# One program for a stack of attention stages, with the single head's context products in the second wide layer

### What does this kernel compute?

```python
x = grouped_attention(x, ctx, mask)          # 32 heads of 8, layer norm behind it
for i in (1, 2):                             # two wide layers: 16 heads of 128, one learned key more
    h = layer_norm(x, ln_scale[i], ln_offset[i])
    x = x + softmax(q(h) @ k(ctx).T / sqrt(128)) @ v(ctx) @ wo[i] + bo[i]
h = layer_norm(x, ln_mlp_scale, ln_mlp_offset)
x = x + gelu(h @ w_fc1 + b_fc1) @ w_fc2 + b_fc2
q, k, v = x @ w_q.T, ctx @ w_k.T, ctx @ w_v.T # single head
x = x + alpha * softmax(q @ k.T / sqrt(256)) @ v @ w_o.T
# latent attention: queries x, keys and values from ctx and x, 16 heads of 16
o = latent_attention(x, concat(ctx, x), mask) @ out_w + out_b + x
o = o * rsqrt(mean(o * o) + 1e-6) * postnorm_w
out = gelu(o @ mlp_w1 + mlp_b1) @ mlp_w2 + mlp_b2 + x
```

### What does the change do?

All stages stand in one block, so that engines meet only at the semaphores of single results. Norms add epsilon as the bias of the square root; the MLP's norm turns X tile by tile and ScalarE and VectorE each scale a half. The single head's key projection and its join go into the first heads of the second wide layer, in place of six unread products at its start; its value projection comes in two halves in the last heads, and the value join behind the layer. The single head adds and turns X tile by tile. The latent attention's values of the context are made in its third step and no longer in the single head. Output projection and second norm work on transposed tiles, with the sum of squares as a product with a matrix of 1/256. The wide layers' output bias is split into two rounded parts, on GpSimd. The later weights are loaded beside groups 1 to 9 of the wide layers and no longer beside groups 11 and 12. Numbers of unread products change.

```diff
-        nc.vector.tensor_scalar(ms[:, :], var, self.eps, None, ALU.add).then_inc(self.var_ready, 1)
...
+    def second_chunk(self, dve):
+        dve.wait_ge(self.transposed, KC * (self.round + 1))
+        self.nc.vector.tensor_scalar(self.hT[:, 1, :], self.ps[:, 1, 0:S], self.scale[:, 1:2], self.offset[:, 1:2],
+                                     ALU.mult, ALU.add).then_inc(self.hT_done, 1)
     def tensor(self, pe):
...
     def tensor(self, pe):
-        for c in range(KC):
-            for t in range(self.nt):
-                if c == 0:
-                    pe.wait_ge(self.tile_normed, t + 1)
+        for t in range(NT):
+            pe.wait_ge(self.tile_normed, NT * self.round + t + 1)
+            for c in range(KC):
                 ins = self.nc.tensor.transpose(self.ps[:, c, t * P:(t + 1) * P], self.xn[:, t, c * P:(c + 1) * P],
                                                self.ident)
-            ins.then_inc(self.transposed, 1)
+                if t == NT - 1:
+                    ins.then_inc(self.transposed, 1)
     def scalar(self, act):
...
-        nc.scalar.activation(self.sd[:, :], self.ms[:, :], ACT.Sqrt).then_inc(self.sd_ready, 1)
+        act.wait_ge(self.var_ready, self.round + 1)
+        nc.scalar.activation(self.sd[:, :], self.mv[:, :, 1], ACT.Sqrt, bias=self.eps).then_inc(self.sd_ready, 1)
...
             return
         table()
+        act.wait_ge(self.transposed, KC * self.round + 1)
+        scaled(self.hT[:, 0, :], 0).then_inc(self.hT_done, 1)
...
+class ProjectedRms:
...
+    def tensor(self, pe):
+        for d in range(KC):
+            pe.wait_ge(self.ready, d + 1)
+            for c in range(KC):
+                ins = self.nc.tensor.matmul(self.ps[:, c, 0:P], self.wo[:, d, c * P:(c + 1) * P], self.inT[:, d, :],
+                                            start=(d == 0), stop=(d == KC - 1))
+                if d == KC - 1:
+                    ins.then_inc(self.projected, 1)
+        unread(self.nc, 3, self.ps_sum, self.ident)
+        pe.wait_ge(self.share_ready, 1)
         for c in range(KC):
-            act.wait_ge(self.transposed, c + 1)
-            scaled(self.hT[:, c, :], c).then_inc(self.hT_ready, 1)
+            pe.wait_ge(self.squared, c + 1)
+            ins = self.nc.tensor.matmul(self.ps_sum[:, 0:P], self.share[:, :], self.squares[:, c, :], start=(c == 0),
+                                        stop=(c == KC - 1))
+        ins.then_inc(self.summed, 1)
+    def scalar(self, act):
+        self.nc.scalar.activation(self.unused[:, 0:1], self.ident[:, 0:1], ACT.Sqrt)
+        act.wait_ge(self.summed, 1)
+        self.nc.scalar.activation(self.sd[:, :], self.ps_sum[:, 0:P], ACT.Sqrt, bias=self.eps
+                                  ).then_inc(self.sd_ready, 1)
+        self.nc.scalar.activation(self.unused[:, 1:2], self.ident[:, 0:1], self.next_func)
+    def vector(self, dve):
+        nc = self.nc
+        for c in range(KC):
+            dve.wait_ge(self.projected, c + 1)
+            nc.vector.scalar_tensor_tensor(out=self.x[:, c, :], in0=self.ps[:, c, 0:P], scalar=self.bo[:, c:c + 1],
+                                           in1=self.residualT[:, c, 0:P], op0=ALU.add, op1=ALU.add
+                                           ).then_inc(self.added, 1)
+            dve.wait_ge(self.added, c + 1)
+            nc.vector.tensor_tensor(self.squares[:, c, :], self.x[:, c, :], self.x[:, c, :], ALU.mult
+                                    ).then_inc(self.squared, 1)
+        dve.wait_ge(self.sd_ready, 1)
+        nc.vector.reciprocal(self.rstd[:, :], self.sd[:, :]).then_inc(self.rstd_ready, 1)
+        dve.wait_ge(self.rstd_ready, 1)
+        for c in range(KC):
+            nc.vector.scalar_tensor_tensor(out=self.hT[:, c, :], in0=self.x[:, c, :], scalar=self.scale[:, c:c + 1],
+                                           in1=self.rstd[:, :], op0=ALU.mult, op1=ALU.mult).then_inc(self.hT_done, 1)
...
+    JOBS = [("k", 0, 0, T0, "dve", -2), ("q", 0, 0, T1, "dve", -2), ("ks", 0, 0, C0, "dve", -2),
+            ("qs", 0, 0, C1, "both", -2), ("ks", 0, 1, S2, "act", -2), ("ks", 0, 2, S3, "dve", -2),
+            ("k", 1, 0, T0, "dve", -2), ("q", 1, 0, T1, "dve", -2), ("ks", 0, 3, C0, "act", -1),
+            ("qs", 1, 0, C1, "both", -1), ("ks", 1, 0, C0, "act", 0), ("ks", 1, 1, C1, "act", 0),
+            ("v", 1, 0, C0, "dve", 1), ("ks", 1, 2, C1, "act", 1), ("v", 0, 0, C0, "dve", 2),
+            ("ks", 1, 3, C1, "act", 2)]
...
+class MLP:
...
+    def tensor(self, pe, fills):
+        nc, w, RING, LAG, nt = self.nc, self.w, self.RING, self.LAG, self.nt
+        tokens = nt * P
+        unread(nc, fills[0], self.psH[:, 0], self.normed.ident)
+        self.normed.tensor(pe)
+        unread(nc, fills[1], self.psH[:, 0], self.normed.ident)
+        pe.wait_ge(w.w1_in, 16)
+        pe.wait_ge(w.w2_in, 16)
+        pe.wait_ge(*self.normed.hT_ready(KC))
+        for f in range(FC + LAG):
...
+        dve.wait_ge(self.addend_ready, 1)
+        for t in range(nt):
+            dve.wait_ge(self.done, t + 1)
+            nc.vector.tensor_tensor(self.target[:, t, :], self.psO[t][:, 0:D], self.addend[:, t, :], ALU.add
+                                    ).then_inc(self.added, 1)
...
+    def split_bias(self, pool):
+        nc, s = self.nc, self.s
+        pool.wait_ge(self.bo_in, 32)
+        nc.gpsimd.memset(self.ones[:, :].bitcast(F32), 1.0).then_inc(s.bo_split, 1)
+        nc.gpsimd.tensor_copy(self.bo_parts[:, 0], self.bo).then_inc(s.bo_split, 1)
+        pool.wait_ge(s.bo_split, 2)
+        nc.gpsimd.tensor_tensor(self.bo_parts[:, 1], self.bo, self.bo_parts[:, 0].bitcast(F32), ALU.subtract
+                                ).then_inc(s.bo_split, 1)
...
+            if p == 0:
+                self.split_bias(pool)
...
         def output(g):
             if g % PAIRS == 0:
                 layer = g // PAIRS
-                pe.wait_ge(self.bo_in, 32)
-                nc.tensor.matmul(psO, self.ones, self.bo[:, layer * D:(layer + 1) * D].unsqueeze(1)
-                                 .broadcast_to([1, NT, D]), start=True, stop=False)
+                if layer == 1:
+                    pe.wait_ge(self.single.left_ready, 1)
+                pe.wait_ge(s.bo_split, 3)
+                for part in range(2):
+                    nc.tensor.matmul(psO, self.ones[:, :], self.bo_parts[:, part, layer * D:(layer + 1) * D].unsqueeze(1)
...
         for layer in range(2):
             h0 = H * layer
             self.normed[layer].tensor(pe)
-            fill(self.FILL, h0)
+            if layer == 0:
+                fill(self.FILL, h0)
+            else:
+                self.single.keys(pe, psQ, 0)
             first_queries(h0)
+            if layer == 1:
+                self.single.keys(pe, psQ, 1)
             for i in range(H + 2):
                 if i == 1:
                     score(h0 + 1, (0,))
+                    if layer == 1:
+                        pe.wait_ge(self.single.copied, 1)
                     queries_and_keys(h0 + 3)
                     score(h0 + 1, (1,))
+                elif layer == 1 and i == 2:
+                    score(h0 + 2, (0,))
+                    pe.wait_ge(s.qk_lo, self.lowered("q", h0 + 2))
+                    self.single.join_keys(pe, psO, 0)
+                    score(h0 + 2, (1,))
                 elif i < H:
                     score(h0 + i)
                 if i == 0:
                     third_queries(h0 + 2)
                 if 4 <= i + 2 < H:
                     queries_and_keys(h0 + i + 2)
+                if layer == 1 and i == 3:
+                    self.single.join_keys(pe, psO, 1)
+                if layer == 1 and i >= H - 1 and i <= H:
+                    pe.wait_ge(s.v_taken, w.ALL)
+                    self.single.values(pe, psV, i - (H - 1))
                 if 1 <= i <= H:
                     turn(h0 + i - 1)
                 for h in self.keys_at(layer, i):
...
                     context(h0 + i - 2)
                 for g in self.values_at(layer, i):
                     values(g)
-                if layer == 1 and i == H - 1:
-                    pe.wait_ge(s.qk_lo, self.lowered("qk", h0 + H - 1))
-                    self.single.keys(pe, psQ)
-                if layer == 1 and i == H:
-                    pe.wait_ge(s.v_taken, w.ALL)
-                    self.single.values(pe, psV)
                 for p in self.output_at(i):
                     output(PAIRS * layer + p)
             if layer == 0:
                 for g in self.first_values(1):
                     values(g)
-        unread(nc, 4, psS[:, 0], self.ident)
+        self.single.join_values(pe, self.banks[:, 5:7])
...
+class SingleHead:
...
+        for t in range(NT):
+            pe.wait_ge(self.x_added, t + 1)
+            turn_x(t)
+        for t in range(NT):
+            pe.wait_ge((self.first_copied, self.second_copied)[t], 1)
+            for c in range(KC):
```

(157 more changed lines are left out.)

1136 lines of the change are left out of this document (499 added, 637 removed).

### What did one profiled run look like?

One profiled execution on the slowest core, in us unless ns is written; L12 is line 12 of the kernel. 1 busy time (PEld: TensorE's weight loads), 2 busy tenths in 40 slices (PEclk: granted clock), 3 DMA queues, 4 the chain that ended last, 5 costly groups with the idle time before them and its releaser, 6 DMA issues. The chain is left out here.

```text
span 318.0 us, 6747 instructions; the slowest of 8 cores (315.9 to 318.0 us)
## 1 busy us (share of the span) xinstructions
PE 288.7 (91%) x2364; PEld 257.9 (81%) x2364; DVE 211.7 (67%) x578; ACT 199.0 (63%) x538; POOL 152.7 (48%) x198
## 2 busy tenths in 40 slices
PE   7889998988999999999889999979998997988776
PEld 7667776777989999999777999979987876765575
DVE  0499999488877877875787787768541034879330
ACT  8599999456666676664667567656443251587262
POOL 8365960756866778877166687373600022000000
PEclk9999999999999999999999999999999999999999
DMA  5799368045765777675446756991300001500000
GB/s 143 172 351 313 122 190 240 27 142 151 187 177 182 224 185 181 208 215 155 146 92 221 203 132 161 324 308 51 134 1 2 0 0 28 238 0 2 2 1 16
DMA packets 10514, 44.75 MB, mean 141 GB/s; under 512 B 1137, under 2 KB 2161, under 8 KB 9202
## 3 DMA queue, kind: packets, MB, share of 16 engines
q1 hardware_dynamic: 7890, 30.17, 31.4%
q0 software_dynamic: 2448, 13.63, 15.3%
q10 hardware_dynamic: 144, 0.52, 0.6%
HBM read 44.19 MB, written 0.13 MB: 139 GB/s over the span
## 5 line engine op out<-in xcount | busy, mean ns | idle before, releaser
L1808 ACT ACTIVATE banks<-banks,wide_nmax 128x257 f32<-128x257 f32 x64 | 28.4, 444 | 43.1 <-DVE wide_nmax L1898 43.1
L1402 POOL TENSOR_TENSOR wide_qkv<-wide_qkv_full,wide_qkv 128x768 fp32r<-128x768 f32 x22 | 40.0, 1845 | 3.1 <-DMA wide_qkv<-in_qkv 2.9
L1561 POOL TENSOR_TENSOR shared<-wide_v_full,shared 128x512 fp32r<-128x512 f32 x16 | 20.6, 1290 | 29.2 <-ACT shared L1801 29.2
L1687 PE MATMUL banks<-shared 128*128 128x258 f32 x192 | 29.8, 286 | 4.3 <-DVE wide_Pr L1908 2.6
L980 ACT ACTIVATE gqa_Sm<-gqa_Sm,gqa_nmax 128x256 f32<-128x256 f32 x64 | 31.9, 503 | 1.5 <-DVE gqa_nmax L1094 1.3
L1712 PE MATMUL banks<-shared 128*128 128x256 f32 x192 | 30.3, 294 | 0.0
L1687 PEld LDWEIGHTS banks<-shared 128*128 128x128 f32 x192 | 25.4, 189 | 5.4 <-DVE wide_Pr L1908 3.1
L1908 DVE TENSOR_SCALAR wide_Pr<-banks,wide_rec 128x256 f32<-128x256 f32 x64 | 28.1, 480 | 1.1
L1729 PE MATMUL banks<-wide_wo,wide_ctxT 128*128 128x256 f32 x192 | 26.0, 283 | 0.8 <-DVE wide_ctxT L1919 0.8
L1898 DVE TENSOR_REDUCE wide_nmax<-banks 128x1 f32<-128x257 f32 x64 | 24.4, 418 | 3.4 <-PE banks L1687 3.3
L1729 PEld LDWEIGHTS banks<-wide_wo,wide_ctxT 128*128 128x128 f32 x192 | 23.8, 188 | 2.8 <-issue 1.5
(11 more groups left out here) (259 smaller groups left out, 739.7 us busy)
## 6 DMA issues: line engine op xcount, KB each, us to landing
wide_qkv_full<-in_qkv SPq DMA_DIRECT2D x16, 768.0 KB, 5.4
wide_qkv<-in_qkv POOLq DMA_DIRECT2D x11, 768.0 KB, 6.1
wide_wo_full<-in_wo SPq DMA_DIRECT2D x16, 256.0 KB, 4.6
wide_qkv_last<-in_qkv POOLq DMA_DIRECT2D x5, 768.0 KB, 5.6
value_rows<-in_bv SPq DMA_DIRECT2D x2, 1024.0 KB, 12.2
learned_value_rows<-in_bias_v SPq DMA_DIRECT2D x2, 1024.0 KB, 16.0
mlp_w<-in_w_fc SPq DMA_DIRECT2D x2, 1024.0 KB, 13.2
mlp_w<-in_mlp_w SPq DMA_DIRECT2D x2, 1024.0 KB, 8.4
```

What stands on the lines that cost most here:

```text
L1402: pool.tensor_tensor(self.qkv[g % self.QKV_RING][:, 1, piece], self.qkv_full[:, g % 2, piece], self.qkv[g % self.QKV_RING][:, 0, piece].bi ...
L1687: ins = nc.tensor.matmul(psS[:, n % RING, 0:self.KW], qk[:, h % QK, x, qt * P:(qt + 1) * P], qk[:, h % QK, y, S:S + self.KW], start=(x, y) ...
L1808: nc.scalar.activation(psS[:, n % RING, 0:self.KS], psS[:, n % RING, 0:self.KS], ACT.Exp, bias=self.nmax[:, n % 4:n % 4 + 1], accum_out=se ...
```

### How fast was the old version?

| what | value |
|---|---|
| time, median of 3 runs | 319.9 us (319.17 to 320.15) |
| the profiled execution | 320.08 us |
| its span, slowest core | 318.0 us |
| granted TensorE clock, all cores | 0.999 to 1.000 |
| TensorE products | 288.7 us busy, 91% |
| VectorE | 211.7 us busy, 67% |
| ScalarE | 199.0 us busy, 63% |
| GpSimd | 152.7 us busy, 48% |
| DMA | 44.75 MB, mean 141 GB/s |

### Faster or slower?

Run time went down by 2.5%.

The changed kernel takes 311.7 us where the kernel before takes 319.9: the ratio is 0.9747 with a 95% interval of 0.9718 to 0.9776, so 2.5% faster.

A forecast was written before the change was run, and what follows sets the result against it. TensorE was taken to limit the two wide layers, and a chain of stages the rest; 2.2 + 3.9 - 1.5 + 2.0 + 0.3 + 0.5 = 7.4 us gained, from 319.9 to 312.5 us, range 308.5 to 315.5 us.

The forecast's parts named there:

- The second wide layer: Context keys and their join (3.8 us) move to this layer's head, 1.9 us leave its end: 0.5 us gained.
- From the wide layers to the MLP: Second wide layer's sum to MLP start: 6.4 us become 4.2 without border, epsilon addition and products ahead of transposes; 2.2 gained.
- From the MLP to the latent attention: MLP's last addition to first latent product: 12.4 us become about 8.5, without two borders and the early values; 3.9 gained.
- The values in the latent stage: The early values come back inside the latent stage, where VectorE waits for them: 1.5 us lost.
- From the last latent output to the last MLP: This stretch falls from 5.9 to 3.9 us without border, transposes and table load ahead of the scaling: 2.0 gained.
- The store: At the kernel's end, a direct store gives 0.3 us.
- The way to the other side: Spread loads and GpSimd bias splitting delay wide-layer weights, half a microsecond in each of 16 groups: about 321 us; slower 0.04.

### Why was the prediction right, and which of its steps missed?

The kernel became 8.2 us faster, from 319.9 to 311.7, because idle time left the chain of stages. The main cause, shown by putting it back, is the borders between blocks: cut again into six blocks, the changed kernel took 315.02 us, 3.3 more, and its stretches between the stages grew by 4.04 us on every core. The second is the place of the single head's products of context and weights in the second wide layer: with its key products back at that layer's end, and its value projection in one piece again, the kernel took 313.60 us, 1.9 more, and the stretches grew by 2.62. (The times, of different rounds, show less than the stretches; one reason is that the slowest core of the changed kernel's profile had fallen behind in the opening stage already.) The spread loads alone, put into the kernel before, gave 318.89 us against 319.22 in the same round; they took 0.26 us off the median core's second wide layer and 1.9 off the slowest. One part of the change cost time: with the latent attention's values of the context made in the single head again, the kernel took 310.35 us, and the two stretches concerned were 0.49 shorter together. Of the 8.22 us by which the stretches of the median cores shrank, some 1.8 are left (8.22 - 4.04 - 2.62 - 0.26 + 0.49), which no run took apart.

The forecast was 312.5 us from a sum of 7.4 us of gain, and the time lay 0.8 below it. The mechanism, idle time that leaves the chain at the borders, was right. Three of the terms missed, by 2.3 us too little gain in one and by 1.0 and 0.4 us too much in two; that the sum came so near is partly luck.

- **The second wide layer: 0.5 us forecast, 2.84 measured on the median core.** The step that failed took the single head's key products for mostly paid for at the layer's head. They were free there: the first heads follow each other at the same spacing with and without them, while the layer's end, from the last reciprocal to the addition to X, fell from 9.88 to 7.53 us. Not all of that is the key products': with them back at the end TensorE also waited 0.46 us for VectorE in a place where the changed kernel makes half of the value projection, which the forecast did not count. The trace of before had it to be read: in the layer's first heads TensorE waited 0.9 and 1.0 us for VectorE, beside six unread products that the new ones replace. The 6.11 us that the forecast read as the layer's idle time are those of a window that takes in the end of the layer before; in the layer they were 5.71, and 1.7 of them a late weight of that core. Of the rest of the gain, 0.26 us is the difference on every core between the layer with spread loads alone (84.06) and with the whole change but the places of these products (83.80). It comes ahead of the first head (0.22), where the norm no longer has its epsilon addition; 0.3 less between the fifth and the sixth head, where the output bias enters, is lost again in the heads behind it. Another 0.26 on the median core, and 1.9 us on the slowest, was a late weight (84.32 and 85.98 against 84.06 us with spread loads); the forecast named the spread loads only as a danger.
- **From the wide layers to the MLP: 2.2 forecast, 2.08 measured.** Right in size. With six blocks 1.41 of it came back, more than the 0.86 us in which VectorE stood idle at the border, as ScalarE then loads the square root's table (1.28 us) behind the border and the root starts 0.63 us after the variance is there. The Trainium skill, "ScalarE activation tables: per-element evaluation and per-set limits", section "Table sets in the compiler and the runtime", says that table loads are placed per block. The trace is in line with that and no test of it: cut into blocks the load starts at 232.34 us, behind the border, and in one block at 229.97, while TensorE still makes the layer's output, but the unused activation that asks for the table stands behind the border too.
- **From the MLP to the latent attention: 3.9 forecast, 3.95 measured (0.43 in the MLP's last addition, 3.52 behind it).** Right in size, but not all of it is gain. With borders 1.71 came back. And 1.52 was the share of the latent attention's values of the context, which the next stage had to pay for.
- **The values in the latent stage: 1.5 lost by the forecast, 1.91 measured.** The move of the latent attention's values of the context out of the single head was put at a small gain (1.89 us off the chain there, 1.5 lost here) and was a small loss: with the values back in the single head its stretch grew by 1.52 us and the latent one shrank by 2.01. The step that failed took TensorE's 1.89 us for the gain of leaving, and gave no row for the 1.5. By the rows, though no run moved it alone, what counts is VectorE, which in the latent stage waits 1.26 us for the values and then has 0.76 us of work on them.
- **From the last latent output to the last MLP: 2.0 forecast, 1.04 measured.** The border (0.68 by the run with six blocks) and the table load did leave the chain; the estimate of what is left was too small. Timeline of the changed kernel:

```profile
294.94 0.29 DVE L659 TENSOR_TENSOR latent_attnT<-banks,latent_R 128x128 f32<-128x128 f32 x1 [2.75 <-PE banks L525]
295.81 0.35 DVE L255 SCALAR_TENSOR_TENSOR mlp_norm_xT<-banks,first_a,xT_later 128x128 f32<-128x128 f32 x1 [0.58 <-PE banks L232]
...
296.78 0.29 DVE L259 TENSOR_TENSOR mlp_norm_squares<-mlp_norm_xT 128x128 f32<-128x128 f32 x1
...
297.66 0.37 ACT L247 ACTIVATE mlp_norm_sd<-banks,eps 128x128 f32<-128x128 f32 x1 [1.54 <-PE banks L240]
...
298.06 0.95 DVE L262 RECIPROCAL mlp_norm_rstd<-mlp_norm_sd 128x128 f32<-128x128 f32 x1 [0.98 <-ACT mlp_norm_sd L247]
299.04 0.61 DVE L265 SCALAR_TENSOR_TENSOR mlp_hT<-mlp_norm_xT,first_a,mlp_norm_rstd 128x128 f32<-128x128 f32 x2
```

  The transposed norm spares the transposes and takes the table load off the chain, but its reciprocal is one of 128 elements in each partition and not of one: 0.95 us against 0.16 before. The projection's last products take 0.6 us between two VectorE steps, and the sum of squares another 0.6 between VectorE's squares (which end at 297.07) and ScalarE's root.
- **The store: 0.3 forecast, without a row, 0.22 measured.** With a border it was 0.24 longer again.
- **The way to the other side, weights held up by the spread loads and the bias splitting, did not happen:** the first wide layer took 84.12 us with the loads beside its groups as without, 84.25 with the whole change, bias splitting included.

### What carries over to other kernels?

Count idle time, not busy time, when work is moved: with eight key products at the end of a stage, and the value projection in one piece, the stage took 2.3 us more than with the keys at its head, where TensorE waited for the first results and made unread products, and half of the values in a wait. A block border can cost more than the idle time it shows (1.41 us for 0.86 here), since work that would prepare for what lies behind it, such as a table load, starts only there. Where one stage's work goes into another, look at which engine stands in its queue until that work is done, not only at the engine that does it.

### What did the runs show of the hardware that was not expected?

VectorE's reciprocal grows with its elements far more than the element-wise products beside it: in float32 it took 0.165 us at 2 elements per partition, 0.246 at 16 and 0.95 at 128, where a product of a 128x128 tile took 0.29. The Trainium skill, "VectorE: DVE Perf Modes", section "First, the fixed hardware budget", says that the reciprocal is an iterative divide with a repeat count of 8; these durations agree in that the reciprocal is the slow one; the repeat count itself no run here shows.

The granted clock fell for a few microseconds on single cores. In the changed kernel's profile cores 0 and 4 have it early; core 0 in windows (start:end, us, then busy us and instructions of TensorE's products, its weight loads, VectorE, ScalarE and GpSimd, granted clock, DMA share, GB/s):

```profile
14.00:18.00 4.00, 3.04 (x19) 2.48 (x18) 1.97 (x10) 1.94 (x6) 3.56 (x7) 1.00 0.94 255
18.00:20.00 2.00, 1.72 (x9) 1.42 (x10) 2.00 (x10) 1.61 (x8) 1.68 (x6) 0.79 1.06 359
20.00:22.00 2.00, 2.00 (x11) 2.00 (x11) 1.92 (x9) 2.00 (x10) 1.75 (x5) 0.50 1.03 363
22.00:24.00 2.00, 2.00 (x25) 1.87 (x28) 1.14 (x4) 1.52 (x6) 0.35 (x2) 0.86 1.03 275
```

At 20 to 22 us it is the lower of TensorE's two levels (1.2 GHz), after a stretch in which TensorE was busy for 3.04 of 4 us. That alone does not tell such a core from the others: core 1 was busy for 3.00 of the same 4 us and kept 1.00. Core 0 reached the first wide layer 1.4 us behind the median core (65.88 against 64.50) and ended last by that: the median span is 8.5 us shorter than in the kernel before, the slowest span only 8.0.
